# Weight preparation as a third stream of chunks in a two-slot decoder kernel

**Profile.** How to read it: one execution, slowest core, us unless ns; L and a number is a source line. 1 busy time by engine, 2 the same in 40 slices (tenths; PEclk the granted TensorE clock), 3 DMA queues, 4 the chain that set the end, 5 groups by cost and what they waited for, 6 DMA issues and landing times.

```text
span 480.0 us, 5912 instructions
## 1 busy us (share of the span) xinstructions
PE 399.5 (83%) x2048; PEld 311.5 (65%) x2048; DVE 346.2 (72%) x590; ACT 251.5 (52%) x510; POOL 182.6 (38%) x211
## 2 busy tenths in 40 slices
PE   3558997955968789999999998588797789999994
PEld 3436886743746576787777776366585656886683
DVE  2499969898999986472478468998599896654530
ACT  4322437344354347477852688502766535765647
POOL 4601446125353843253150342434734414730103
PEclk9969999877789789999999999795899899999998
DMA  5994100010000000000100001000000000000002
GB/s 144 253 261 126 45 0 1 2 44 1 1 0 0 1 0 1 1 2 0 43 2 1 0 2 44 0 2 1 1 0 0 0 3 1 0 1 0 1 0 89
DMA packets 17372, 12.90 MB, mean 27 GB/s; under 512 B 6759, under 2 KB 16320, under 8 KB 17344
## 3 DMA queue, kind: packets, MB, share of 16 engines
q1 hardware_dynamic: 16880, 12.32, 8.4%
q10 hardware_dynamic: 144, 0.20, 0.8%
q0 software_dynamic: 320, 0.02, 0.0%
HBM read 10.23 MB, written 2.10 MB: 26 GB/s over the span
## 4 chain that ended last, share of the span: by engine, by line
PE 46%; DVE 34%; ACT 9%; issue 4%; DMA 2%; POOL 2%; SPq 1%; POOLq 0%; ACTq 0%; DVEq 0%
PE bank L640 7%; PE bank L605 7%; PE bank L621 6%; PE bank L767 4%; PE bank L749 4%; PE bank L587 4%; DVE arena L1429 3%; PE bank L671 3%; DVE arena L1432 3%; DVE pad L1397 3%; DVE colmax L1406 3%; DVE arena L1458 3%; DVE arena L1353 3%; PE bank L738 2%; DVE pad L1401 2%
## 5 line engine op out<-in xcount | busy, mean ns | idle before, releaser
L1023 POOL TENSOR_TENSOR rstd<-vareps,halfneg 128x2 f32<-128x2 f32 x48 | 33.7, 703 | 159.5 <-ACT xn L847 78.4
L1471 DVE TENSOR_REDUCE smax<-bank 128x8 f32<-128x512 f32 x32 | 22.0, 687 | 37.0 <-PE bank L749 36.7
L621 PE MATMUL bank<-W_out_sb,arena 128*128 128x256 f32 x128 | 35.3, 432 | 6.9 <-ACT arena L960 6.9
L621 PEld LDWEIGHTS bank<-W_out_sb,arena 128*128 128x128 f32 x128 | 26.9, 217 | 13.2 <-ACT arena L960 6.9
L749 PE MATMUL bank<-kbd,arena 128*128 128x512 f32 x64 | 34.4, 619 | 0.1
L1458 DVE SCALAR_TENSOR_TENSOR arena<-pad,acs,arena 128x512 f32<-128x512 f32 x32 | 30.4, 953 | 5.6 <-POOL arena L1106 5.3
L587 PE MATMUL bank<-eye_sb,xn 128*128 128x128 f32 x128 | 22.0, 302 | 12.9 <-POOL xn L1031 9.7
L767 PEld LDWEIGHTS bank<-vbd,arena 128*128 128x128 f32 x256 | 31.3, 192 | 1.6 <-DVE arena L1485 1.2
L767 PE MATMUL bank<-vbd,arena 128*128 128x34 f32 x256 | 31.6, 270 | 0.5 <-DVE arena L1485 0.3
L1406 DVE TENSOR_REDUCE colmax<-arena 128x512 f32<-128x2048 f32 x8 | 30.1, 3766 | 2.4 <-ACT arena L937 2.2
L932 ACT ACTIVATE pad<-bank,fc,fcs 128x512 f32<-128x512 f32 x32 | 24.6, 771 | 12.5 <-PE bank L697 12.3
(11 more groups left out here) (206 smaller groups left out, 1082.6 us busy)
## 6 DMA issues: line engine op xcount, KB each, us to landing
xin<-in_x_dram SPq DMA_DIRECT2D x4, 512.0 KB, 3.8
arena<-in_L_ffn_w_dram SPq DMA_DIRECT2D x2, 1024.0 KB, 7.4
out_dram<-arena SPq DMA_DIRECT2D x8, 256.0 KB, 2.2
pad<-in_L_attn_W_in_dram SPq DMA_DIRECT2D x2, 512.0 KB, 8.1
arena<-in_L_attn_w_in_dram SPq DMA_DIRECT2D x2, 256.0 KB, 4.5
arena<-in_L_xattn_W_dram SPq DMA_DIRECT2D x1, 512.0 KB, 3.9
W_out_sb<-in_L_attn_W_out_dram SPq DMA_DIRECT2D x1, 512.0 KB, 5.7
arena<-in_dft_dram SPq DMA_DIRECT2D x2, 256.0 KB, 5.4
```

The source lines that it names most:

```text
L621: last = pe.matmul(p[tt // 2][:, tt % 2 * D:(tt % 2 + 1) * D], lhs[:, k, tt * P:(tt + 1) * P], weights[:, k, :], start=row is None and k = ...
L1023: done(pool.tensor_tensor(rstd[s][:, 2 * h:2 * h + 2], vareps[s][:, 2 * h:2 * h + 2], halfneg[:, 0:2], ALU.pow), "rstd", s)
```

**Old kernel.**

| what | value |
|---|---|
| time, median of 3 executions | 482.64 us (481.30 to 486.24) |
| the profiled execution's own time | 481.83 us |
| its span in the trace | 480.0 us |
| TensorE (PE) busy, matmuls | 399.5 us, 83% |
| VectorE (DVE) busy | 346.2 us, 72% |
| ScalarE (ACT) busy | 251.5 us, 52% |
| GpSimd (POOL) busy | 182.6 us, 38% |
| mean granted TensorE clock | 0.926 of full speed |
| chain that ended last | PE 46%, DVE 34%, ACT 9%, issue 4%, DMA 2% |

**Task.**

```python
x = ln(x + L0_attn(x))    # projection to 3 streams, 3-tap conv, product, long convolution, projection
x = ln(x + L0_xattn(x))   # x @ W1.T + mean(ctx) @ W2.T + b
x = ln(x + L0_ffn(x))     # quantised x, ternary weights, 3-tap conv, silu, quantised h, ternary weights
x = ln(x + L1_attn(x))    # gated projection, 4-tap conv, silu, projection
x = ln(x + L1_xattn(x))   # 16-head attention against 64 context rows
x = ln(x + L1_ffn(x))     # real(ifft(fft(x) @ w)) + bias, one 256x256 matrix once prepared
```

**Change tried.** The preparation becomes a third program (digit 2 in the strings), with new strings for all engines. Its jobs get turns of their own in the lists of slot 1's banks, put ahead of certain turns of batch 1 (`BEFORE`), and its own step counter on VectorE. Its buffers no longer stand in the way of batch 1's first stages: `scratch` is added, `xT` and `xlo` share one place, and the raw FFN weights lie where `W_in_top` and `W_in_lo` are written later; `W_in` is loaded after the FFN weights have been transposed. The second x is loaded fifth, behind `eye`, the first x and `w_in`. Thirteen small loads (filter, taps, biases) move from SyncE's queue to ScalarE's, ahead of ScalarE's first chunk.

```diff
+BEFORE = {
+    "x1.0": ["filt1"], "x1.1": ["filt2"], "u.0": ["filt3"],
+    "y.0": ["w1T", "q1.0", "q1.2"], "y.1": ["w2T", "q1.1", "q1.3"],
+    "v.0": ["ctxT", "abssum"], "v.1": ["part2"],
+    "o.0": ["q2.0", "q2.2", "vj.0"], "o.1": ["q2.1", "q2.3", "kT", "vj.1"],
+    "x3.0": ["fA", "fM"], "x3.1": ["fB"],
+}
+TURN, SEQ = {}, {}
+for s in range(SLOTS):
+    for b, names in TURNS.items():
+        seq = []
+        for r in range(ROUNDS):
+            for name in names:
+                if s == 1 and r == 0:
+                    seq += BEFORE.get(name, [])
+                seq.append((r, name))
...
 MERGE = {
     "pe":
-        "100100101010100100101111111111010001100101101110011000011111111100111001001010001101100000000011"
...
+        "202121011210100022200002001122222222122211100001111000000020020211111110111000000010010111101111"
...
     "dve":
-        "000100001100001110010101111100110000010111110010000001110000111101010011011101001111101010100000"
...
+        "201100212211200001002010211001020222022022222212200120101001111111100000000110000000010010010010"
...
             def program(s):
-                if s == 1:
-                    yield from prepare()
                 for r in range(ROUNDS):
                     yield from batch(s, r)
-            return [program(s) for s in range(SLOTS)]
+            return [program(s) for s in range(SLOTS)] + [prepare()]
...
-                for src, dst in ((fw1, fw1b[0:3]), (fb1.rearrange("(o d) -> o d", o=1), fw1b[3:4]),
-                                 (fw2, fw2_sb), (fw3, fw3_sb), (time0, f_t0),
-                                 (fb2.rearrange("(p o) -> p o", o=1), f_b2)):
-                    load("filter", dst, src)
...
+                load_x(1)
                 load("xw", xw_nat, chunks(xw))
...
-                sp.wait_ge(job_done, JOB["w2T"][0] + 1)
-                load("dft", dft_sb[0], chunks(dft[0:D]))
-                load("dft", dft_sb[1], chunks(dft[D:2 * D]))
-                wait_job_read(sp, "part2")
-                load_x(1)
+                Side(sp, 1, 0).full("q1.3")
+                Side(sp, 1, 0).full("q2.3")
+                for k in range(KD):
+                    load("W_in", W_in_nat[:, k, :], W_in[k * P:(k + 1) * P])
...
+            def take_turn(s, r, name):
+
+                b, n = TURN[s, r, name]
+                if n > 1:
+                    pe.wait_ge(bank_read[s][b], n - 1)
+                return bank[s][b]
+
             def job(name):
-                n = JOB[name][0]
-                if n >= 4:
-                    wait_job_read(pe, JOBS[n - 4][0])
-                return job_bank(name)
+                return take_turn(1, 0, name)
...
+            def load(name, dst, src):
+                act.dma_start(dst, src).then_inc(w_loaded[name], 16)
+
+            with nc.allow_non_contiguous_dma(reason="small per-channel constants"):
+                for src, dst in ((fw1, fw1b[0:3]), (fb1.rearrange("(o d) -> o d", o=1), fw1b[3:4]),
+                                 (fw2, fw2_sb), (fw3, fw3_sb), (time0, f_t0),
+                                 (fb2.rearrange("(p o) -> p o", o=1), f_b2)):
+                    load("filter", dst, src)
+                for i, c in enumerate((0, 2 * D)):
+                    e = slice(2 * i, 2 * i + 2)
+                    load("uconst", uc[:, e, TAPS0 + 1], column(b_in[c:c + D]))
+                    load("uconst", uc[:, e, 0:TAPS0], w_conv[c:c + D].rearrange("(c p) o j -> p c (o j)", p=P))
+                    load("uconst", uc[:, e, TAPS0], column(b_conv[c:c + D]))
+                load("uconst", fbc[:], column(filt_bias))
             merged("act", slot_programs(prepare, batch))
```

More of the change, by code:

```diff
@@ L48 @@
 }
[L49 to L57, removed]
+JOBS = {"filt1": "act", "filt2": "act", "filt3": "act", "w1T": "dve", "w2T": "act", "ctxT": "act", "part2": "dve",
+        "abssum": "dve", "kT": "dve", "vj.0": "dve", "vj.1": "dve", "fA": "act", "fB": "act", "fM": "dve"}
+JOBS.update({f"q1.{i}": "act" for i in range(4)})
+JOBS.update({f"q2.{i}": "dve" for i in range(4)})
+PREP = SLOTS
+BEFORE = {
[14 more added lines that the diff above has]
+                seq.append((r, name))
+        SEQ[s, b] = seq
+        for n, key in enumerate(seq):
+            TURN[(s,) + (key if isinstance(key, tuple) else (0, key))] = (b, n + 1)
 POOL_CONSTS = 11
@@ L122 @@
+        "000000111111000011110000100111011001100011010010001110101010001110011111000011110000111100011111"
+        "11",
 }
@@ L130, in sb, with shared @@
             return ctx.enter_context(nc.sbuf_tensor(name, shape, dt))
+        def shared(first, *others):
+            tensors = []
+            for name, shape, dt in others:
+                with nc.sbuf_tensor(name, shape, dt) as t:
+                    tensors.append(t)
+            return [sb(*first)] + tensors
         def sem(name):
@@ L140, in build @@
         ready = {name: [sem(f"{name}_ready{s}") for s in range(SLOTS)] for name in PER_BATCH}
-        vec_step = [sem(f"vec_step{s}") for s in range(SLOTS)]
+        vec_step = [sem(f"vec_step{s}") for s in range(SLOTS + 1)]
         w_loaded = {n: sem(f"ld_{n}") for n in
@@ L211, in build @@
         xn = [sb(f"xn{s}", [P, NT, D]) for s in range(SLOTS)]
-        xT = [sb(f"xT{s}", [P, KD, S]) for s in range(SLOTS)]
+        xT, xlo = zip(*[shared((f"xT{s}", [P, KD, S], F32), (f"xlo{s}", [P, KD, S], F32R)) for s in range(SLOTS)])
         xhi = [sb(f"xhi{s}", [P, KD, S], F32R) for s in range(SLOTS)]
-        xlo = [sb(f"xlo{s}", [P, KD, S], F32R) for s in range(SLOTS)]
         res = [sb(f"res{s}", [P, NT, D]) for s in range(SLOTS)]
@@ L273, in build @@
         wv_sb = carve(1, 11 * S, KD, D)
[L274 to L276 removed]
+        xw2 = scratch[:, 0]
+        ctx_nat = scratch[:, 1]
+        ctxT = scratch[:, 2]
         ctxT2 = xn[1][:].rearrange("p t d -> p (t d)").rearrange("p (k n) -> p k n", k=KD)
@@ L291, in build @@
         brow = [[misc[:, i * D:(i + 1) * D] for i in range(3)],
[L292 to L298, removed]
+                [misc[:, 3 * D:4 * D]] + [misc0[:, 3 * P + i * D:3 * P + (i + 1) * D] for i in range(2)]]
+        brow_b = [[kbd[0][:, n, i * D // 2:(i + 1) * D // 2].bitcast(BF16) for i in range(3)] for n in range(2)]
+        toep_rev = misc0[:, 0:3 * P]
+        hrow = kT[0:1].rearrange("p k n -> p (k n)")
         class Side:
@@ L394, in _ @@
                 load("wout", w_out_sb[:], chunks(w_out))
+                for src, dst in ((chunks(Wk), wk_sb), (chunks(Wv), wv_sb), (column(bk), bk_sb[:]),
+                                 (bv.partition_broadcast(P), bvb), (head_mask, mask_sb[:])):
+                    load("kv", dst, src)
                 load("cffn", fc[:, :, 0:TAPS_F], cw.rearrange("(c p) o j -> p c (o j)", p=P))
                 load("cffn", fc[:, :, TAPS_F], column(cb))
-                for k in range(KD):
-                    load("W_in", W_in_nat[:, 2 * k:2 * k + 2, :],
-                         W_in[k * P:(k + 1) * P].rearrange("p (c n) -> p c n", c=2))
                 load("c1", ac[:, :, 0:TAPS1], cw1.rearrange("(c p) o j -> p c (o j)", p=P))
@@ L402, in _ @@
                 load("W_out", W_out_sb[:], chunks(W_out))
-                for src, dst in ((chunks(Wk), wk_sb), (chunks(Wv), wv_sb), (column(bk), bk_sb[:]),
-                                 (bv.partition_broadcast(P), bvb), (head_mask, mask_sb[:])):
-                    load("kv", dst, src)
                 for src, dst in ((chunks(Wq), wq_sb[:]), (column(bq), bq_sb[:]), (chunks(Wo), wo_sb[:])):
                     load("attn", dst, src)
-                load("dft", dft_sb[2], chunks(dft[2 * D:3 * D]))
+                for i in range(3):
+                    load("dft", dft_sb[i], chunks(dft[i * D:(i + 1) * D]))
                 load("dft", wf_nat[0], chunks(wfr))
                 load("dft", wf_nat[1], chunks(wfi))
-                sp.wait_ge(job_done, JOB["w2T"][0] + 1)
-                load("dft", dft_sb[0], chunks(dft[0:D]))
-                load("dft", dft_sb[1], chunks(dft[D:2 * D]))
-                wait_job_read(sp, "part2")
-                load_x(1)
+                Side(sp, 1, 0).full("q1.3")
+                Side(sp, 1, 0).full("q2.3")
+                for k in range(KD):
+                    load("W_in", W_in_nat[:, k, :], W_in[k * P:(k + 1) * P])
             for b in range(B):
@@ L448, in prepare @@
                 p = job("filt1")
-                job_end(pe.matmul(p[0:FW, 0:1], fw1b, f_t0, start=True, stop=True))
+                job_end("filt1", pe.matmul(p[0:FW, 0:1], fw1b, f_t0, start=True, stop=True))
                 yield
@@ L452, in prepare @@
                 p = job("filt2")
-                job_end(pe.matmul(p[0:FW, 0:1], fw2_sb, f_h1, start=True, stop=True))
+                job_end("filt2", pe.matmul(p[0:FW, 0:1], fw2_sb, f_h1, start=True, stop=True))
                 yield
@@ L456, in prepare @@
                 p = job("filt3")
-                job_end(pe.matmul(p[0:1, 0:D], f_h2, fw3_sb, start=True, stop=True))
```

(92 more changed lines are left out.)

109 lines of the change are left out of this document (48 added, 61 removed).

**Predicted.** The prediction took VectorE to bound the kernel where the change acts; gains of 3, 5 and 5 us against a 2 to 3 us loss gave 482.6 - 13 + 2.6, about 472 us, 8 times in 10 between 455 and 491 us.

**Outcome.** Slower: a run takes 0.87% more time than it did.

The changed kernel takes 486.49 us (median) against 482.50 us before: ratio 1.0087, 95% interval 1.0070 to 1.0103. The profiled execution has a span of 485.7 us against 480.0 us. It is slower, and by less than 1%.

What follows compares the result with a forecast made beforehand.

Steps and rivals of the forecast that it cites:

- the sum: Whole-kernel forecast: 482.6 us before, minus 13 us of gains, plus 2.6 us of loss, about 472 us.
- the strongest way to the other side: FFNs and attentions of both batches coincide, each of two rounds losing 10 us of overlap: about 492 us; no separate chance.
- the gain at the start: Up to 168 us: 3 us from the filter's rows coming sooner, 5 us from batch 1 filling VectorE's gaps.
- the filter: At the start, VectorE's 6.18 us wait for the filter's DMA shrinks only in part: 3 us gained.
- VectorE's gaps up to 168 us: VectorE's idle time up to 168 us, filled by the earlier batch 1: 5 us gained.
- weight splits that come later: At the start, splits delayed behind ScalarE's 13 DMA issues and the row split placed first: 2 to 3 us lost.
- The gain at the end, 5 us: At the end, where the last batch runs alone with VectorE busy 5.14 of 12 us: 5 us gained.

**Why the prediction was wrong.**

The forecast was 472 us, with 491 us as the top of its range; the change made the kernel 4.0 us slower (482.50 to 486.49 us, ratio 1.0087 with interval 1.0070 to 1.0103). The time lies in the range, the direction was wrong.

**The main cause: the new order keeps the two batches nearly in step.** In the old order the weight preparation, standing ahead of slot 1's first batch, gave slot 1 a lag of about a quarter of a batch: the FFN's first column maximum, a reduction that VectorE takes twice for each batch, came in slot 1 49.7 us after slot 0 in the first round and 62.7 us after it in the second, and a batch takes about 204 us. While one batch was in the VectorE-bound FFN, TensorE had work of the other. With the preparation as a stream of its own, the batches reach that reduction 26.9 us apart in the first round and 7.9 us apart in the second. From 336 to 360 us VectorE is busy 23.79 of 24 us and TensorE 4.18; from 288 to 384 us TensorE runs 303 matmul records against 341. These 38 records are run afterwards, when TensorE is nearly full anyway (95.28 of 101.7 us): at 0.19 us each (101.7 us for the 538 that follow 384 us), an estimate of 7 us, and the span grew by 5.7 us. The number that shows the cause: with 24 us of the FFN's VectorE work taken from both kernels (a column maximum over a quarter of its rows), the kernel before gained 5.2 us and the changed one 17.1 us, so that the change was then 8.0 us faster. And of two kernels with the changed buffers and with the small loads back on SyncE's queue, which differ in the order alone, the one with the old order took 483.5 us and the one with the new order 489.3 us. With the in-step order put into the kernel before, from the third sublayer on and with nothing else of the change, that kernel took 509.4 us and showed the same pattern; most of its loss lies ahead of 168 us, where one order goes over into the other (479 matmul records by then against 580), so it does not tell what the order costs.

**The step that failed: the in-step order was made the exception.** The prediction named the mechanism, FFNs of both batches and attentions of both coinciding, at 10 us for each of two rounds, and left it out of the sum as the strongest way to the other side. It belonged in the sum. The strings in the diff say that the slots advance side by side, and the profile before says what each sublayer is bound by; both were known. The size named, 20 us in all, was too large. From the fourth of the eight column maxima to the end the changed kernel takes 348.2 us and the kernel before 331.9 us, 16.3 us more, but 10.6 us of this are given back because that reduction comes at 137.5 us instead of 148.1 us. That lead is the same in-step order seen from the other side, and not the gain at the start that the sum counted: by work done the changed kernel was never ahead, with 350 matmul records by 96 us against 357, and 570 by 168 us against 580.

**The gain at the start, 3 + 5 us, came to 2 us at most, and the loss there was about twice the sum's.** For the filter the sum had 3 us, and VectorE used its rows 2.0 us sooner (22.92 instead of 24.89 us): near. For VectorE's gaps up to 168 us, to be filled by batch 1, it had 5 us, and VectorE did 71.25 us of work in the first 96 us against 71.96 us before, and 137.49 us by 168 us against 139.91 us: nothing. What the early batch could have filled, the start lost. Against the change the sum had 2 to 3 us for weight splits that come later, behind ScalarE's 13 issues and a row split placed first on VectorE. The projection that needs these splits began 5.4 us later (15.84 instead of 10.39 us), and ScalarE evicted it at 18.86 us instead of 13.42 us. ScalarE, issuing until 9.2 us, made the upper part of the weights at 10.62 us instead of 6.93 us. VectorE made the lower part at 14.53 us instead of 8.02 us, since the row split stands ahead of it, and for that VectorE waited 10.4 us, until 11.80 us, for the row of a bias. A wait that the sum did not have came nearly as late: TensorE ends at 15.0 us instead of 10.2 us what stands ahead of this projection, now with batch 1's transposes and more of the filter's products among it. The small constants on ScalarE's queue take 7.6 to 9.9 us to land instead of 2.1 to 2.3 us, and the rows of the biases, on GpSimd's queue as before, 5.5 to 6.1 us instead of 2.2 to 2.7 us, while SyncE's queue has issued 4.25 MB by 6.9 us. The Trainium skill, "DMA: Bandwidth & Descriptors", section "Issuing engines are not separate DMA queues", states that DMAs started by different engines run on the same 16 DMA engines and interleave. The landing times here agree. In the old order, where this delay is not hidden, it cost the most of 1.2%: the changed loads and buffers under the old order took 487.3 us, and with the small loads back on SyncE's queue 483.5 us. So the old order alone did not bring the time back. Under the change's own order putting the loads back alone did not help either (489.3 us), because the second x then came later and TensorE's order has batch 1's transposes between those of batch 0; the first projection was evicted at 18.51 us, hardly sooner. The late loads alone cost 3.8 us, the new order alone 5.8 us, both together 3.0 us.

**The gain at the end, 5 us, did not come either.** The last batch no longer runs alone there, but TensorE was already full at the end before (11.51 of 12 us from 432 to 444 us, and 12.00 now). VectorE's idle time there cost nothing, and a second batch in the same stretch only adds to TensorE's queue.

**What stays open.** How fast the change would be with a lag between its slots and no joint between two orders was not measured. The kernel joined for that (the changed start, the old relative order from the third sublayer on) took 494.4 us. Its fourth column maximum came at 158.5 us, 21 us later than in the changed kernel and 10 us later than in the kernel before; behind that it ran as the kernel before, 332.6 us. These runs exchange whole orders, so the lag is not separated from whatever else differs in the strings; that it is the lag is read from the waits and from the runs with less FFN work.

**What to carry to other kernels.**

When two instances of the same program share the engines and its stages are bound by different engines, their lag is a resource. Before taking away what makes one instance late, see from the stretches what each stage is bound by, and read from the order on each engine whether the stages will still cover each other. Count idle time as gain only where that engine bounds the stretch, and see what work of the other engine is left for later. Small loads that work waits for go ahead of the large ones: moved to another queue beside them they came late here. Whether the queue matters when they are ahead was not measured.

The Trainium skill, "Perfetto Trace Analysis", section "Optimization Strategy", says that a kernel whose most-contended engine changes over time may gain by interleaving those regimes. The pair of runs with less FFN work agrees: the same 24 us were worth 5.2 us where the regimes overlap and 17.1 us where they do not.

**What the runs showed of the hardware.**

A 1 KB load took 2.1 us from issue to landing where the large loads ahead of it (1.25 MB) had been issued 6 us or more earlier, and 9.9 to 10.8 us where several megabytes had been issued just ahead on another engine's queue. A queue whose own issues had not moved felt it too: GpSimd's 1 KB rows of the biases, issued from 4.5 to 6.2 us in both kernels, took 2.3 to 2.7 us before and 5.5 to 6.1 us in the changed kernel. TensorE's granted clock was 0.50 of full speed, the lower of its two levels (1.2 of 2.4 GHz), from 336 to 360 us, where TensorE was busy 4.18 of 24 us; it was back at 1.00 from 384 us on, after a stretch with 17.29 of 24 us busy.
